# Splitting the weight fold and the token split around the start of a gated network, and moving the last batch's chain and the key rotation to later units

## The edit

`fold_u_pe` is called in two halves: four of the eight pairs before the products `mix_pe(3, ..)` of the last batch, four behind them. The network's units 0, 1 and 2 each wait only for the copy that empties their own banks, no longer all for the last. The split of x into fp16 parts goes by batch (256 tokens) instead of by two; for batches 2 and 3 its high part is made by ScalarE. On VectorE the norm of batch 2 comes after the residual and statistics of batch 3. Batch 3's quantised transposes move from behind unit 1 to behind unit 2, its context products from 2 to 3, its last transpose from 5 to 6, and the four steps of the key rotation from behind units 6 to 9 to behind units 9 to 12.

```diff
@@ -221,7 +221,7 @@
                   "q_am q_ar q_dve q_done q_t q_ts "
                   "a_v a_vs a_pj a_qk a_init a_s a_mx a_mt a_aug a_t a_ex a_o a_os a_c a_ot "
                   "b_dve b_v b_q b_t b_ts b_mm b_sc "
-                  "c_w c_x c_mm c_sg c_h "
+                  "c_w c_x c_xh c_mm c_sg c_h "
                   "d_pj d_evA d_evB d_s d_mx d_ex d_n d_nd d_tr d_pt d_pv d_z "
                   "e_qc e_qcs e_w e_pj e_dv e_ab e_sum e_half e_s e_mx e_ex e_n e_nd e_tr e_pt e_pv e_z "
                   "g_mix g_rt g_r1 g_r1d g_ex g_r2 g_cn g_ct g_cts g_c8 g_c8s g_mm g_sg g_pr g_w g_mxd g_yt g_yts").split():
@@ -339,10 +339,10 @@
                                    ident[0:KVC, 0:KVC])
             ins.then_inc(S["f_tok"], 1)
 
-        def fold_u_pe(pe):
+        def fold_u_pe(pe, half):
 
             pe.wait_ge(S["f_as"], 2)
-            for p in range(PAIRS):
+            for p in range(4 * half, 4 * half + 4):
                 b = (1, 2, 4, 5)[p // 2]
                 if p == 4:
                     pe.wait_ge(S["a_ex"], STEPS)
@@ -668,9 +668,10 @@
             output(ROUNDS - 1, 1)
             fold_tok_pe(pe)
             ctx_pe(pe, 2, 1)
+            fold_u_pe(pe, 0)
             mix_pe(pe, 3, 0)
             mix_pe(pe, 3, 1)
-            fold_u_pe(pe)
+            fold_u_pe(pe, 1)
 
         def attn0_act(act):
             def queries(r):
@@ -852,9 +853,9 @@
             sums(ROUNDS - 1)
             heads(ROUNDS - 1)
             ctx_dve(dve, 2, 1)
-            split_x_dve(dve, 0)
-            ctx_norm_dve(dve, 2, 0)
-            ctx_norm_dve(dve, 2, 1)
+            for b in (0, 1):
+                split_hi(dve.tensor_copy, dve, b)
+                split_lo_dve(dve, b)
 
         def attn0_pool(pool):
 
@@ -1085,26 +1086,31 @@
             act.copy(xT[:, :, 2 * b * P:(2 * b + 2) * P],
                      turn_bank(b).rearrange("p (k n) -> p k n", k=KD)).then_inc(tails["B"]["xt"], 1)
 
-        def split_x_dve(dve, n):
-
-            c = slice(n * 512, (n + 1) * 512)
-            dve.wait_ge(tails["B"]["xt"], 2 * n + 2)
-            if n == 0:
-                dve.wait_ge(S["a_o"], 2 * ROUNDS - 1)
-            dve.tensor_copy(xsplit[:, 0, :, c], xT[:, :, c]).then_inc(S["c_x"], 1)
-            dve.wait_ge(S["c_x"], 2 * n + 1)
+        def split_hi(copy, eng, b):
+
+            c = slice(b * SEQ, (b + 1) * SEQ)
+            eng.wait_ge(tails["B"]["xt"], b + 1)
+            if b == 0:
+                eng.wait_ge(S["a_o"], 2 * ROUNDS - 1)
+            copy(xsplit[:, 0, :, c], xT[:, :, c]).then_inc(S["c_xh"], 1)
+
+        def split_lo_dve(dve, b):
+
+            c = slice(b * SEQ, (b + 1) * SEQ)
+            dve.wait_ge(S["c_xh"], b + 1)
             dve.tensor_tensor(xsplit[:, 1, :, c], xT[:, :, c], xsplit[:, 0, :, c], ALU.subtract).then_inc(S["c_x"], 1)
 
 
 
 
         def stage_c_pe(pe):
-            pe.wait_ge(S["f_us"], 5)
             pe.wait_ge(S["c_w"], 4)
             for m in range(2 * NIC):
                 c, n = m % NIC, m // NIC
                 if c == 0:
                     pe.wait_ge(S["c_x"], 2 * n + 2)
+                if m < 3:
+                    pe.wait_ge(S["f_us"], (2, 3, 5)[m])
                 if m == 1:
                     pe.wait_ge(tails["B"]["res"], 6)
                 if m >= 3:
@@ -1117,14 +1123,15 @@
                 ins.then_inc(S["c_mm"], 1)
                 if m == 1:
                     norm_turn_pe(pe, 2)
+                if m == 2:
                     quant_x_pe(pe, 3)
-                if m == 2:
+                if m == 3:
                     ctx_pe(pe, 3, 0)
                     ctx_pe(pe, 3, 1)
-                if m == 5:
+                if m == 6:
                     norm_turn_pe(pe, 3)
-                if 6 <= m < 10:
-                    key_rope_pe(pe, (m - 6) // 2, m % 2)
+                if 9 <= m < 13:
+                    key_rope_pe(pe, (m - 9) // 2, (m - 9) % 2)
 
             def mm(i, out):
 
@@ -1151,18 +1158,23 @@
                                scale=sgate[:, m % NIC:m % NIC + 1]).then_inc(S["c_sg"], 1)
                 if m == 1:
                     norm_turn_act(act, 2)
+                    split_hi(act.copy, act, 2)
+                if m == 2:
                     quant_x_act(act, 3)
-                if m == 2:
+                if m == 3:
                     ctx_act(act, 3, 0)
                     ctx_act(act, 3, 1)
-                if m == 5:
+                if m == 6:
                     norm_turn_act(act, 3)
+                    split_hi(act.copy, act, 3)
                 if m in (9, 11):
                     widen(act, 4 + (m - 9) // 2)
             tail_act(act, "C")
 
         def stage_c_dve(dve):
             mix_dve(dve, 3)
+            ctx_norm_dve(dve, 2, 0)
+            ctx_norm_dve(dve, 2, 1)
             mix_norm_dve(dve, 3)
             scale_x_dve(dve, 3)
             mul_x_dve(dve, 3)
@@ -1178,17 +1190,19 @@
             for m in range(2 * NIC):
                 gated(m)
                 if m == 2:
+                    split_lo_dve(dve, 2)
+                if m == 3:
                     ctx_dve(dve, 3, 0)
                     ctx_dve(dve, 3, 1)
-                if m == 3:
                     ctx_norm_dve(dve, 3, 0)
+                if m == 4:
                     ctx_norm_dve(dve, 3, 1)
                 if m == 6:
-                    split_x_dve(dve, 1)
-                if 6 <= m < 10:
-                    key_rope_turn_dve(dve, (m - 6) // 2, m % 2)
-                if m in (7, 9):
-                    key_rope_dve(dve, (m - 7) // 2)
+                    split_lo_dve(dve, 3)
+                if 9 <= m < 13:
+                    key_rope_turn_dve(dve, (m - 9) // 2, (m - 9) % 2)
+                if m in (10, 12):
+                    key_rope_dve(dve, (m - 10) // 2)
 
             def residual(i, bk, r):
                 dve.tensor_tensor(r, bk[:, 0:D], sdn[:, :], ALU.mult).then_inc(S["c_x"], 1)
```

## The computation

```
x = layernorm(x + attn0(x))                       # stage A
x = layernorm(x + fp8(x) @ fp8(ctx)^T)            # stage B, a product per batch of 256 tokens
x = layernorm(x + ffn0(x))                        # stage C
  gate = silu((x @ w_gate) * s_gate); up = (x @ w_up) * s_up     # 256 -> 1024
  ffn0 = ((gate * up) @ w_down) * s_down                         # 1024 -> 256
# later, in stage E: k_rope = rope(kv_c @ W_kr); out = (attn @ (kv_c @ W_uv)) @ W_o,
# for which W_uv and W_o are multiplied together once per head ("fold_u")
```

## Baseline

| what | us |
|---|---|
| time, median of 3 runs (lowest to highest) | 928.94 (928.47 to 929.35) |
| the profiled execution: its time, its span | 925.41, 923.6 |
| PE busy in the span | 870.4 (94%) |
| VectorE busy in the span | 583.4 (63%) |
| ScalarE busy in the span | 413.7 (45%) |
| 203.0 to 223.3 us: PE busy of 20.30, granted clock | 16.82, 0.92 |
| 223.3 to 248.7 us (first part of stage C): PE, VectorE, ScalarE busy of 25.40, granted clock | 23.01, 19.20, 10.82, 1.00 |
| 248.7 to 287.0 us (its rest and its tail): PE busy of 38.30, granted clock | 38.30, 1.00 |

### Its profile

One profiled execution on the slowest core, in us unless ns is written; L12 is line 12 of the kernel. 1 busy time (PEld: TensorE's weight loads), 2 busy tenths in 40 slices (PEclk: granted clock), 3 DMA queues, 4 the chain that ended last, 5 costly groups with the idle time before them and its releaser, 6 DMA issues.

```text
span 923.6 us, 14786 instructions
## 1 busy us (share of the span) xinstructions
PE 870.4 (94%) x5008; PEld 585.7 (63%) x5008; DVE 583.4 (63%) x1946; ACT 413.7 (45%) x1031; POOL 84.9 (9%) x147
## 2 busy tenths in 40 slices
PE   5799888898999999999999999999999999999996
PEld 4444545454477777677777688884666666784553
DVE  4588797987744554545454453227888888556766
ACT  2466565656312444444444342005677777323221
POOL 1000111101015600000000000110000000110101
PEclk9899999999999999999999999999999999999998
DMA  9500000000030100001001000002000000000000
GB/s 319 229 2 2 1 1 1 1 2 24 1 126 1 35 18 27 25 17 34 17 17 34 17 0 1 1 27 88 1 1 0 0 0 0 1 1 1 12 12 23
DMA packets 8637, 25.83 MB, mean 28 GB/s; under 512 B 1840, under 2 KB 4272, under 8 KB 7600
## 3 DMA queue, kind: packets, MB, share of 16 engines
q1 hardware_dynamic: 8592, 25.23, 7.7%
HBM read 24.18 MB, written 1.05 MB: 27 GB/s over the span
## 4 chain that ended last, share of the span: by engine, by line
PE 81%; DVE 13%; ACT 3%; issue 1%; DMA 1%; POOL 0%; SPq 0%; POOLq 0%; DVEq 0%; ACTq 0%
PE bank L1211 12%; PE bank L1642 8%; PE bank L1217 6%; PE bank L1257 6%; PE bank L1424 5%; PE bank L554 5%; PE bank L1412 4%; DVE rope_t L766 4%; PE bank L1441 4%; PE bank L1432 3%; PE bank L1448 3%; PE bank L1137 3%; PE bank L1249 3%; PE bank L1235 3%; PE bank L1241 2%; PE bank L1114 2%
## 5 line engine op out<-in xcount | busy, mean ns | idle before, releaser
L1211 PE MATMUL bank<-xT,wD 128*128 128x512 f32 x256 | 120.1, 593 | 1.1 <-ACT att L1300 1.1
L766 DVE TENSOR_REDUCE rope_t<-bank 128x2 f32<-128x512 f32 x128 | 83.2, 685 | 29.4 <-PE bank L546 29.2
L721 ACT ACTIVATE att<-bank 128x1024 f32<-128x1024 f32 x64 | 65.6, 1025 | 68.1 <-PE bank L554 68.1
L1360 DVE COPY big<-bank 128x256 f32 (+1 forms) x64 | 27.2, 425 | 103.5 <-PE bank L1250 103.3
L1307 ACT ACTIVATE E<-E,nmax 128x128 f32<-128x128 f32 (+1 forms) x128 | 57.1, 447 | 77.3 <-DVE nmax L1343 77.3
L1642 PE MATMUL bank<-big,xT 128*128 128x512 f32 x160 | 72.6, 596 | 0.0
L1211 PEld LDWEIGHTS bank<-xT,wD 128*128 128x128 f32 x256 | 46.2, 190 | 34.4 <-issue 31.6
L1424 PE MATMUL bank<-keys,att 128*128 128x256 f32 x256 | 65.8, 380 | 0.7 <-DVE nmax L1541 0.7
L1323 ACT COPY PT<-bank 128x384 f32<-128x384 f32 x64 | 30.6, 478 | 78.3 <-PE bank L1241 78.3
L554 PE MATMUL bank<-E,PT 32*128 32x256 f32 x352 | 52.0, 410 | 12.8 <-DVE rope_t L766 5.9
L1217 PEld LDWEIGHTS bank<-wD,xT 128*128 128x128 f32 x512 | 62.0, 192 | 2.0 <-issue 0.5
(11 more groups left out here) (238 smaller groups left out, 1830.7 us busy)
## 6 DMA issues: line engine op xcount, KB each, us to landing
wD<-in_wD SPq DMA_DIRECT2D x16, 384.0 KB, 3.1
big<-in_wF SPq DMA_DIRECT2D x1, 2560.0 KB, 8.8
big<-in_woE SPq DMA_DIRECT2D x1, 2048.0 KB, 18.1
woD<-in_woD SPq DMA_DIRECT2D x1, 2048.0 KB, 9.0
xT<-in_xT SPq DMA_DIRECT2D x1, 1024.0 KB, 4.9
keys<-in_wqk SPq DMA_DIRECT2D x1, 1024.0 KB, 7.0
woD<-in_ctxtok SPq DMA_DIRECT2D x2, 512.0 KB, 9.2
big<-in_ctxT SPq DMA_DIRECT2D x1, 1024.0 KB, 9.7
```

The source lines that it names most:

```text
L721: act.activation(et(r, kt)[:, pair * 1024:(pair + 1) * 1024], bank2[2][:, :], ACT.Exp).then_inc(S["a_ex"], 1)
L766: dve.tensor_reduce(mpad[r % 2][qt].rearrange("p (i d) -> p i d", d=HD0)[:, 2 * m:2 * m + 2, 0], bank[s_bank(n, jj)].rearrange("p (i n) -> ...
L1211: ins = pe.matmul(bk[:, :], wD[par][:, c % 2, k, :], xT[:, k, (c // 2) * 512:(c // 2) * 512 + 512], start=(k == 0), stop=(k == KD - 1))
```

## Measured

The kernel now needs 0.62% less time.

The changed kernel took 923.29 us (median of 4, 922.08 to 923.50) against 928.75 us (median of 4, 928.47 to 929.35) for the one before: 0.9938 of the time, 95% interval 0.9920 to 0.9955, so 5.5 us less where 2.3 were forecast.

A forecast was written before the change was run, and what follows sets the result against it. TensorE was taken to bound the stretch: 1.25 us banked, less 0.4 of new waiting, plus 1.44 of waiting gone, made 2.3 us, so 928.9 - 2.3 = 926.6 us, 8 times in 10 between 925.4 and 928.3.

The forecast's parts named there:

- the 1.84 us of matmuls that leave the path: Ahead of the last batch's products: about half of the 3.67 us fold fits into TensorE's 2.54 us idle time.
- unit 0 can start right behind the second half, at 213.79 + 5.20 + 1.84 = 220.8: After the fold, with the copies no longer awaited: unit 0 starts 2.4 us sooner than at 223.28.
- VectorE's quantisation of batch 3 still ends at 227.4: VectorE, batch 3: the quantisation's end does not move, its first gated product follows, and unit 3 starts near 228.2.
- 1.25 us banked: Batch 3's last transpose comes at 236.5, not 236.02, with seven units behind it, not six: 1.75 - 0.5 us gained.
- 0.4 us of new waiting for the split: Behind batch 3's last transpose: new waiting for the split of the last half costs about 0.4 us of the gain.
- the 1.44 us that the rotation waited: Later units: the rotation no longer meets the split on VectorE, so TensorE's wait of 1.44 us goes.

## Review

### Why the prediction fell short

**The main cause.** The direction was right, the size was not: 5.5 us came where 2.3 were forecast. The forecast priced the fold that moves into TensorE's idle time ahead of the last products by the 1.84 us of matmuls that leave the path. What it is worth above all is that TensorE no longer sits idle for 2.54 us there, so that its clock does not fall to 1.2 GHz. The 16 matmuls of the last batch's products, right behind the gap, took 5.20 us in the trace before (granted clock 0.57 from 213.4 to 217.4 us) and 3.69 in the changed kernel (1.00). In all five traces with half the fold in the gap they took 3.69, in all three without it 5.20, 5.23 and 6.75. With half the fold merely added there, and nothing taken away, the kernel before took 925.06 us in place of 927.30, the medians of 12 and 35 executions (ratio 0.9980, 0.9971 to 0.9989); in the traces its stretch from the transposes at the end of stage A to the down projection is 1.13 us shorter. With the changed kernel's whole fold put back behind the last products, the products took 6.75 us and the kernel 925.76 (ratio 0.9979, where the changed kernel had 0.9956).

**The step that failed** is that the last products' 5.20 us were taken as their price whatever stands ahead of them, so that the clock was put at nothing. It stands in two places: "unit 0 can start right behind the second half, at 213.79 + 5.20 + 1.84 = 220.8", and "VectorE's quantisation of batch 3 still ends at 227.4", on which the times of unit 3 and of the last transpose were built. Counted from the transposes at the end of stage A, unit 0 began 9.39 us later in the changed kernel (220.87 - 211.48), not 10.9 (220.8 - 209.90), and the quantisation ended 16.06 us behind them and not 17.48, 1.4 sooner. The clock stood in plain view: 0.92 in the stretch of 203 to 223 us. The Trainium skill, page "TensorE: Matmul & The Clock Gate", section "Part 1: The HAM clock gate", names the two levels, 1.2 GHz for an idle and 2.4 for a busy TensorE. The traces agree: the same matmuls take 6.75 us where the granted clock is at 0.50 for nearly all of them and 3.69 where it is at 1.00, 1.8 to 1.

**What was right.** The rest of the sum held. The last transpose of batch 3 was to come 0.5 us later than before but with one unit more behind it, 1.25 us banked. It came 1.02 us sooner, counted from the transposes at the end of stage A (25.10 us behind them and not 26.12); without the 1.51 of the clock (5.20 - 3.69) that would be 0.5 later. The forecast had 0.4 us of new waiting for the split, measured 0.33, and had the 1.44 us that the rotation waited gone, and they are. In all, the stretch from the transposes to the down projection went from 48.99 to 45.30 us; of the 3.69, 1.51 are the clock and 2.18 the shorter path, against 2.3 forecast. That split is a subtraction, and holds for the new order of the units: in the old order the filled gap brought 1.13, since TensorE then waited for VectorE ahead of batch 3's transposes 0.56 us and not 0.18.

**Which part of the change brought the 2.2.** Hardly the lighter fold: with the half fold as a filler and the whole fold still on the path, the stretch took 45.47 us, only 0.2 more than with half of it ahead of the last products (45.27), because VectorE's quantisation of batch 3 holds TensorE up after unit 2 anyway. So some 2.0 us are the waits by bank, the split by batch and the later places of batch 3's chain and the rotation, together; they were not run one by one. They also carry the clock's gain: with the fold in halves and the old order of the units, the kernel took 927.42 us, no faster than 927.30 (0.9997). TensorE reached batch 3's transposes sooner, waited 2.29 us for VectorE, and in the profiled execution the clock fell there, unit 2 taking 3.23 us in place of 1.89.

**Why 5.5 us and not 3.7.** The executions of the kernel before lie in three groups, near 925.3, 927.2 and 928.9 us (10, 31 and 15 of 56 on one chip). Two things at least make them. At the start of the program the first values projection (16 matmuls) takes 3.72 us in three of the eight traces and 5.3 to 6.1 in the others. And the fall of the clock behind the gap costs 1.5 us, as in the profiled execution before, or 3.1, as in the trace with the whole fold put back behind the last products; that the slowest group has both is an estimate, since no execution of it was profiled. For it speak the sums, 925.4 + 2.0 for the start + 1.6 for the longer fall = 929.0, and the mean clocks: 27 of the 56 executions, all of the slowest group among them, show 0.986 to 0.988, and none of the 26 executions of kernels with the gap filled and no like one opened is below 0.989. Against it speaks that the trace with the 3.1 has a mean clock of 0.989; where the rest of the 0.987 is lost is not shown. All four timed executions of before lay in the slowest group. The change takes the second away, in either size: if they had the 3.1, 2.2 + 3.1 = 5.3 us, near the 5.5 measured. Over a mixture of the groups, in a later comparison, the gain was 4.35 us by the medians (927.07 to 922.72), so some 1 us of the 5.5 is the draw. The forecast began from 928.9 us but took its rows from an execution of 925.4; that 3.5 us lay between the two was on record, and should have been explained or put into the range.

### What to carry to other kernels

Where TensorE waits some 2.5 us and works hard right after, price the gap at more than its length: compare the mean time of the same matmuls behind it and elsewhere, and read the granted clock of that stretch alone. Work pulled into such a gap pays even where it is then waited away later, as long as it does not open a like gap further on: here a wait of 2.29 us two units later took the whole gain back. When the profiled execution and the timed ones differ by more than the effect in question, find out first in which stretches executions can differ.

### What was not expected of the hardware

- A wait of 2.54 us brought the clock down in every one of three traces, for part of the matmuls behind it (5.20 and 5.23 us in place of 3.69) or for nearly all of them (6.75). One of 2.29 us, in one trace, did so too, about half a us after the work had begun again. Waits of 0.7 to 1.4 us between the transposes and the down projection brought it down in none of the eight traces.
- Adding 1.84 us of useless matmuls made a kernel that is busy on TensorE for 94% of its span 0.2% faster by the medians, and taking the same 1.84 us off its path in the same place made it no faster.
- Executions of one kernel, on one chip, lie in groups some 1.8 us apart. The section of the Trainium skill's page "TensorE: Matmul & The Clock Gate" named above says that a kernel's number of slow first matmuls varies between runs; the 3.72 against 5.3 to 6.1 us of the first values projection would agree, but the granted clock is given as 1.00 there. That the fall at a gap in the middle of a kernel varies too is suggested by the 5.20 and 6.75 us behind the same wait, which stand in traces of two kernels; no two traces of one kernel show it.
